# Another SBUF layout, and the last batch's output steps between the thirds of the first expert tiles

**Trace summary.** One profiled execution on the slowest core, in us unless ns is written; L12 is line 12 of the kernel. 1 busy time (PEld: TensorE's weight loads), 2 busy tenths in 40 slices (PEclk: granted clock), 3 DMA queues, 4 the chain that ended last, 5 costly groups with the idle time before them and its releaser, 6 DMA issues.

```text
span 566.3 us, 10081 instructions
## 1 busy us (share of the span) xinstructions
PE 497.4 (88%) x3514; PEld 359.1 (63%) x3514; DVE 327.7 (58%) x738; ACT 179.4 (32%) x374; POOL 220.5 (39%) x235
## 2 busy tenths in 40 slices
PE   3959697999998989989986599799999999999990
PEld 1432353456554655546534488799999999999980
DVE  4358664875889776788256356855444453544420
ACT  1330153765566645755751311010110101011100
POOL 3320010221342265145418604764544445156542
PEclk9985597999999998999996689899999999999995
DMA  8299644724556091929267403754444344635321
GB/s 290 100 160 213 153 109 60 143 34 100 70 116 96 32 188 59 140 75 363 97 230 248 130 21 60 174 93 78 69 74 72 70 75 69 198 62 85 55 39 19
DMA packets 48177, 64.00 MB, mean 113 GB/s; under 512 B 5364, under 2 KB 38332, under 8 KB 48096
## 3 DMA queue, kind: packets, MB, share of 16 engines
q1 hardware_dynamic: 39104, 48.88, 36.4%
q0 software_dynamic: 9024, 14.47, 15.1%
HBM read 44.05 MB, written 21.39 MB: 116 GB/s over the span
## 4 chain that ended last, share of the span: by engine, by line
PE 48%; DMA 21%; issue 10%; DVE 10%; POOL 4%; SPq 3%; ACT 2%; DVEq 0%; POOLq 0%; ACTq 0%
PE mx L854 17%; DMA out<-xs,arena 9%; PE st L864 6%; DMA arena<-split_dram 6%; PE pv L975 5%; PE mx L931 4%; PE st L958 3%; SPq L531 3%; PE misc L910 3%; DMA split_dram<-arena 3%; PE mx L935 2%; PE misc L997 2%; DMA out<-sum_dram 2%; DVE row_max L1254 1%; PE st L962 1%
## 5 line engine op out<-in xcount | busy, mean ns | idle before, releaser
L854 PE MATMUL mx<-arena 128*128 128x128 f32 x1248 | 157.0, 281 | 8.8 <-DVE arena L1158 8.8
L854 PEld LDWEIGHTS mx<-arena 128*128 128x128 f32 x1248 | 152.6, 197 | 12.1 <-DVE arena L1158 10.4
L1254 DVE TENSOR_REDUCE row_max<-mx 128x1 f32<-128x512 f32 (+3 forms) x176 | 108.3, 637 | 42.4 <-PE mx L935 40.6
L776 ACT ACTIVATE arena<-st 128x512 f32<-128x512 f32 (+1 forms) x176 | 92.7, 555 | 55.6 <-PE st L962 53.2
L1164 DVE TENSOR_TENSOR arena<-arena,mx 128x512 f32<-128x512 f32 x39 | 26.8, 687 | 106.9 <-PE mx L854 106.9
L931 PE MATMUL mx<-arena 96*128 96x128 bf16 (+3 forms) x256 | 70.1, 332 | 21.1 <-DMA arena<-split_dram 15.9
L725 ACT ACTIVATE arena<-mx 128x512 f32<-128x512 f32 x39 | 23.3, 597 | 200.7 <-PE mx L854 200.7
L864 PE MATMUL st<-arena 128*128 x312 | 73.9, 380 | 0.9 <-DVE xs L1180 0.9
L650 POOL DMA_INDIRECT sum_dram<-xs,arena x26 | 41.4, 1593 | 75.4 <-DVE xs L1180 74.8
L958 PE MATMUL st<-arena 99*128 99x512 bf16 (+3 forms) x256 | 63.0, 307 | 0.0
L931 PEld LDWEIGHTS mx<-arena 96*128 96x128 bf16 x256 | 22.6, 104 | 63.7 <-DVE row_max L1254 27.5
(11 more groups left out here) (178 smaller groups left out, 537.1 us busy)
## 6 DMA issues: line engine op xcount, KB each, us to landing
arena<-split_dram SPq DMA_DIRECT2D x96, 128.0 KB, 6.0
arena<-w SPq DMA_DIRECT2D x24, 512.0 KB, 8.7
split_dram<-arena SPq DMA_DIRECT2D x16, 384.0 KB, 2.3
arena<-routed_dram SPq DMA_DIRECT2D x39, 129.5 KB, 2.1
xs<-x SPq DMA_DIRECT2D x4, 512.0 KB, 8.8
sum_dram<-xs SPq DMA_DIRECT2D x4, 512.0 KB, 10.1
arena<-wmod SPq DMA_DIRECT2D x3, 512.0 KB, 6.4
mods<-mod_dram SPq DMA_DIRECT2D x1, 1536.0 KB, 8.6
```

Of the source, the lines that this page charges most:

```text
L776: act.activation(probs[k][:, h0:h0 + nh, :], src, ACT.Exp).then_inc(exp_done, 1)
L854: ins = pe.matmul(bank[:, i * P:(i + 1) * P], up_w[k % 2][:, which, j, i * P:(i + 1) * P], xg_cols[:, j, :], start=(i == 0 and j == 0), st ...
L1254: dve.tensor_reduce(row_max[:, u % 2, i, h0:h0 + nh], mx[f % 2][:, 0:nh * w].rearrange("p (h s) -> p h s", h=nh), AX_X, ALU.max).then_inc( ...
```

**Starting point.**

| what | value |
| --- | --- |
| time, median of 3 runs | 570.66 us (568.32 to 572.77) |
| the profiled execution's own time | 568.03 us |
| span of its profile | 566.3 us |
| mean granted TensorE clock | 0.923 of full speed |
| TensorE matmul busy | 497.4 us (88%) |
| VectorE, ScalarE, GpSimd busy | 327.7, 179.4, 220.5 us |

**Task.**

```python
mod = (silu(c) @ wmod).reshape(4, 6, 1, 256)
sa, ca, ga, sb, cb, gb = ...                       # six rows per sequence; ga, gb kept at 0.25 or more in size
h = layernorm(x) * (1 + ca) + sa
x = x + ga * (causal_attention(h, 16 heads of 16) @ Wo.T)
h = layernorm(x) * (1 + cb) + sb
probs = softmax(h @ gate_w)                        # 8 experts
w, idx = top_k(probs, 2)
y = sum over the two experts of w * (silu(h @ w1[e]) * (h @ w3[e])) @ w2[e]
x = x + gb * y
```

**Modification.** Batch 3's back steps no longer stand ahead of tile 0: the first three do, the other 21 are put in pairs behind the thirds of the first tiles ("tile": gate product, "tile_up": up product, "tile_down": the previous tile's down product), and behind them the eleven parts of batch 3's routing, one to a third. Batch 2's back steps lie wholly in unit 6, its routing and its table in units 6.8 to 7.65. All of the experts' weights are fetched in units 6 and 7; for that the layout of SBUF is another (input rows and modulation of batches 0 to 2, q, k and v weights now lie in the arena and are overwritten by weights; the tiles' row ring lies where a z buffer was). The first group has 11 tiles instead of 12 and the last 14 instead of 13; the row ring has 7 places instead of 8, and rows are fetched 4 tiles ahead instead of 6.

```diff
-FIRST, LAST = 12, 13
+FIRST, LAST = 11, 14
-XG_RING, Y_RING, GB_RING = 8, 6, 4
-AHEAD = 6
+XG_RING, Y_RING, GB_RING = 7, 6, 4
+AHEAD = 4
...
-    "first_tiles": ((-0.066, 0.603), None),
-    "last": ((0.4, 1.197), (1, 1)),
+    "back_2": (0.11, 0.78),
+    "route_2": ((0.8, 0.82), (0.82, 1.05), (1.08, 1.1), (1.1, 1.14), (1.15, 1.4), (1.4, 1.65)),
...
+def back_steps(tiles):
+    kinds = ("z_rows", "z_cols", "out_rows", "norm2", "h2_cols", "router")
+    return [(kinds[n - j], t) for n in range(len(tiles) - 1 + len(kinds)) for j, t in enumerate(tiles)
+            if 0 <= n - j < len(kinds)]
...
-        if s >= 2:
+        if 2 <= s < UNITS:
             b, half = (s - 2) // 2, s % 2
             first = b * TT + 2 * half
...
+            if b < B - 2:
+                spread(s, "back", back_steps((first, first + 1)))
+            elif half == 0:
+                spread(s, WHEN["back_2"], back_steps(range(first, first + TT)))
...
-        if s == UNITS:
-            spread(s, "first_tiles", [("counts", 0), ("table", 0)])
-            spread(s, (0.1, 0.1), [("weights", e) for e in (6, 7)])
+        if s == UNITS - 2:
+            b = B - 2
+            gate, choose, rank, tiles, early, late = WHEN["route_2"]
+            spread(s, gate, [("gate", b)])
+            spread(s, choose, [("choose", b, n) for n in range(4)])
+            spread(s, rank, [("rank", b)])
+            spread(s, tiles, [("counts", 0), ("table", 0)])
+            spread(s, early, scatters(b)[:TT])
+            spread(s, late, scatters(b)[TT:])
...
         if s == UNITS - 2:
-            spread(s, (0, 0), [("weights", e) for e in range(EARLY, 4)])
+            spread(s, (0, 0), [("weights", e) for e in (1, 2, 3, 5)])
         if s == UNITS - 1:
-            spread(s, (0, 0), [("weights", e) for e in range(4, 6)])
+            spread(s, (0, 0), [("weights", e) for e in (6, 7, 4)])
     b = B - 1
+    back = back_steps(range(b * TT, (b + 1) * TT))
+    route = [[("gate", b)], [("choose", b, 0)], [("choose", b, 1)], [("choose", b, 2)], [("choose", b, 3)],
+             [("counts", 1), ("rank", b)], scatters(b)[:TT], [("table", 1)], scatters(b)[TT:], [("fill",)], [("table", 2)]]
+    beside = [back[n:n + 2] for n in range(3, len(back), 2)] + route
+    tiles = back[:3]
+    for k in range(TILES):
+        for part in ("tile", "tile_up", "tile_down"):
+            tiles += [(part, k)] + (beside.pop(0) if beside else [])
     return ([("norm_stats", 0), ("norm_rows", 0), ("h_cols", 0, 0), ("h_cols", 0, 1), ("constants", 0)] +
-            [step for *_, step in sorted(timed)] +
-            [("gate", b), ("tile", 0), ("choose", b, 0), ("choose", b, 1), ("tile", 1),
-             ("choose", b, 2), ("choose", b, 3), ("tile", 2), ("counts", 1), ("rank", b), ("tile", 3)] +
-            scatters(b)[:TT] + [("tile", 4)] + scatters(b)[TT:] + [("table", 1), ("fill",), ("tile", 5), ("table", 2)] +
-            [("tile", k) for k in range(6, TILES)])
+            [step for *_, step in sorted(timed)] + tiles)
...
-                    if e < 4:
+                    if e in (1, 2, 3):
                         sp.wait_ge(pv_done, 4 * (GROUPS - 4))
-                    elif e < 6:
-                        sp.wait_ge(pv_done, 4 * (GROUPS - 2))
+                    elif e == 5:
+                        sp.wait_ge(h2_ready, 2 * TT)
+                        sp.wait_ge(st_filled, SLOTS * (GROUPS - 4))
+                    elif e < 8 and e != 4:
+                        sp.wait_ge(st_filled, SLOTS * (GROUPS - 2))
                     else:
-                        sp.wait_ge(pv_done, 4 * GROUPS)
+                        sp.wait_ge(x1_stored, 16 * B)
+                        sp.wait_ge(xn2_ready, (B - 1) * TT)
                     load_weights(e, last_w_loaded)
...
                         for i in range(TT):
                             sp.wait_ge(scattered[i], 16 * 2 * (B - 1))
-                        sp.wait_ge(pv_done, 4 * GROUPS)
+                        wait_filled(sp, ("z_rows", (B - 1) * TT - 1))
                         for k in range(AHEAD):
                             load_rows(k)
...
+                if k == FIRST:
+                    pool.wait_ge(x1_stored, 16 * (B + 1))
```

More of the change, by code:

```diff
@@ L134, in attention_steps @@
             spread(s, "h_cols", [("h_cols", b, 0), ("h_cols", b, 1)])
-        if s >= 2:
+        if 2 <= s < UNITS:
             b, half = (s - 2) // 2, s % 2
             first = b * TT + 2 * half
[L138 to L148, removed]
+            if b < B - 2:
+                spread(s, "back", back_steps((first, first + 1)))
+            elif half == 0:
+                spread(s, WHEN["back_2"], back_steps(range(first, first + TT)))
+        if s in (4, 6):
             b = s // 2 - 2
@@ L225, in build @@
         sum_dram = nc.dram_tensor("sum_dram", [N + P, D], F32)
-        arena = sb("arena", [P, EARLY * WCOLS + 28160 + TT * D + 4 * T])
+        arena = sb("arena", [P, 40448])
         weights = arena[:, 0:E * WCOLS].rearrange("p (e n) -> p e n", e=E)
@@ L242, in build @@
         v_rows = [scratch(TT * NH * 32).rearrange("p (i h d) -> p i h d", i=TT, h=NH)]
+        wqk_sb = scratch(2 * DK * D).rearrange("p (w j n) -> p w j n", w=2, j=DK)
+        wv_sb = scratch(DK * D).rearrange("p (j n) -> p j n", j=DK)
+        xs_early = scratch((NT - TT) * D).rearrange("p (t d) -> p t d", t=NT - TT)
+        mods_early = scratch(2 * 3 * D).rearrange("p (b m d) -> p b m d", b=2, m=3)
         stacks = [[scratch(HU * T // 2).bitcast(BF16).rearrange("p (h t) -> p h t", h=HU) for _ in range(2)]
@@ L247, in build @@
         k_stack = [stacks[turns.index(i)][1] for i in range(STACKS)]
+        free_late = place[0] - 2 * HU * T // 2
         probs_all = scratch(HG * (512 + 384 + 256 + 128))
@@ L260, in build @@
         mod_rows = probs_all[0:B, DK * 6 * D:DK * 6 * D + 6 * D]
-        place[0] = E * WCOLS
-        xg = [scratch(ROW) for _ in range(XG_RING)]
+        xg = [z_all[0][:, i * ROW:(i + 1) * ROW] for i in range(XG_RING)]
+        place[0] = free_late
         xg_cols = scratch(D).rearrange("p (j t) -> p j t", j=DK)
@@ L266, in build @@
         hidden = [scratch(F).rearrange("p (j t) -> p j t", j=FK) for _ in range(2)]
+        y_rows = [scratch(D) for _ in range(Y_RING)]
+        gb_rows = [scratch(D) for _ in range(GB_RING)]
         up_w = [scratch(W2).rearrange("p (c j f) -> p c j f", c=2, j=DK) for _ in range(2)]
-        xs = sb("xs", [P, NT, D])
-        wqk_sb = sb("wqk_sb", [P, 2, DK, D])
-        wv_sb = sb("wv_sb", [P, DK, D])
+        xs_late = sb("xs_late", [P, TT, D])
+        mods_late = sb("mods_late", [P, 2, 3, D])
         wo_sb = sb("wo_sb", [P, DK, D])
@@ L274, in build @@
         gate_sb = sb("gate_sb", [P, DK, E])
-        mods = sb("mods", [P, B, 3, D])
         mod_cols = sb("mod_cols", [P, 4, B])
@@ L316, in build @@
         tags = sb("tags", [P, NT, TAGS], I32)
-        y_rows = [xs[:, i, :] for i in range(Y_RING)]
-        gb_rows = [xs[:, Y_RING + i, :] for i in range(GB_RING)]
         null_rows = sb("null_rows", [P, ROW])
@@ L439, in wait_evacuated, with xs_of, mods_of @@
             eng.wait_ge(act_evac if who == "act" else dve_evac, count)
+        def xs_of(b):
+            return xs_early[:, b * TT:(b + 1) * TT, :] if b < B - 1 else xs_late[:, :, :]
+        def mods_of(b):
+            return mods_early[:, b] if b < 2 else mods_late[:, b - 2]
         def stack_turn(u):
@@ L449, in _ @@
             xv = x.rearrange("b (i p) d -> b p i d", p=P)
-            sp.dma_start(xs[:, 0:TT, :], xv[0]).then_inc(x_loaded[0], 16)
+            sp.dma_start(xs_of(0), xv[0]).then_inc(x_loaded[0], 16)
             wmod_cols = wmod.rearrange("(j p) n -> p j n", p=P)
@@ L454, in _ @@
                 sp.dma_start(wqk_sb[:, n], w.rearrange("(j p) n -> p j n", p=P)).then_inc(attn_w_loaded, 16)
-            sp.dma_start(wv_sb[:, :, :], wv.rearrange("(j p) n -> p j n", p=P)).then_inc(attn_w_loaded, 16)
+            sp.dma_start(wv_sb, wv.rearrange("(j p) n -> p j n", p=P)).then_inc(attn_w_loaded, 16)
             sp.dma_start(wo_sb[:, :, :], wo.rearrange("(j p) n -> p j n", p=P)).then_inc(attn_w_loaded, 16)
@@ L460, in _ @@
             for b in range(1, B):
-                sp.dma_start(xs[:, b * TT:(b + 1) * TT, :], xv[b]).then_inc(x_loaded[b], 16)
+                sp.dma_start(xs_of(b), xv[b]).then_inc(x_loaded[b], 16)
             def load_weights(e, done):
@@ L512, in _ @@
                     sp.wait_ge(mod_stored, 16)
-                    sp.dma_start(mods[:, :, :, :].rearrange("p b m d -> p b (m d)"),
-                                 mod_dram[:, 2 * D:5 * D].partition_broadcast(P)).then_inc(mods_loaded, 16)
+                    for n, half in enumerate((mods_early, mods_late[:, :, :, :])):
+                        sp.dma_start(half.rearrange("p b m d -> p b (m d)"),
+                                     mod_dram[2 * n:2 * n + 2, 2 * D:5 * D].partition_broadcast(P)).then_inc(mods_loaded, 16)
                 if key[0] == "split":
```

(51 more changed lines are left out.)

**Effect.** Slower: a run takes 1.1% more time than it did.

The changed kernel takes 574.61 us (median of 18 runs, 569.90 to 577.28), the kernel before 569.59 us beside it (18 runs, 564.89 to 573.64). The medians differ by 5.0 us, or 0.9%; the ratio on record, worked out from the single runs, is 1.0106, with a 95% interval of 1.0079 to 1.0134, so the kernel became slower. Medians in this document are of all runs, ratios leave out runs in a second, slower state of the chip. The profile's span grew from 566.3 to 575.3 us.

What follows compares the result with a forecast made beforehand. It took TensorE as always busy in the steady tiles, waiting for VectorE in the first, and a row-store chain as the end. Minus 23, plus 10, 2 and 1 gave minus 10 to 13 us: 558 us, range 549 to 566.

Steps and rivals of the forecast that it cites:

- the gap behind attention: From attention's end to tile 0: three back steps and two weight copies remain, 6 us instead of 29.4, minus 23.
- The last term: Units 6 and 7, attention's last two: batch 2's routing and the two late experts fall there, allowed 1 us.
- The tiles: First seven tiles: batch 3's back work costs TensorE plus 10 us; stalls for VectorE become 11 to 13, plus 2.
- One reading behind it: Tiles 0 to 6 before the change: 9.6 us more than seven steady tiles, mostly waits for VectorE, 8.8 us.
- The end: Row stores behind the output copy: 14 instead of 13, about 4.9 us each; moves with the tiles, keeping the gain.
- The other side: Slower case, 573 us: back-step waits in every third, clock at half, shorter row ring stalling tiles; slower given 0.07.

**Why the prediction was wrong.**

The forecast was 558 us, 2% faster; the kernel became slower, 574.61 us against 569.59 (medians; the ratio on record is 1.0106). The sum had four terms: minus 23 us in the gap behind attention, plus 10 for work moved into the first tiles, plus 2 for stalls there, and plus 1 for what moves into units 6 and 7, the last two of attention's eight. They add up to minus 10; 558 us took nearly 13 off. The last term failed: the two units took 52.63 us instead of 41.35, which is 11.3 us and not 1.

**The failing step.** The prediction counted batch 2's routing and the two late experts as what falls into units 6 and 7, and put at nothing, without a reason, the third thing that the diff does there: it packs batch 2's 24 back steps (output projection, second norm and router of four blocks of 128 rows) between 6.12 and 6.77 of the list of steps, in which unit 6 stands at 6 to 7, where the kernel before spread them from 6.14 to 7.23. That packing is the main cause of the slower time. With only those steps packed the same way, in the kernel before, the two units took 52.08 us and the kernel 578.14 us, 9.6 us slower than before. With those steps back at their old places in the changed kernel, batch 2's routing behind them and one expert fetched later, the two units took 42.45 us and the kernel 565.39 us, faster than before by 3.2 us (ratio 0.9924).

**Why packing costs that much.** Unit 6 had no room: before, TensorE was busy 25.43 of its 25.99 us. In the packed order four blocks' norms meet the eight scatters of batch 1 (they carry its normed rows to a table in DRAM), which read the buffer that the norms overwrite and are issued by GpSimd, the engine that also finishes each norm. The trace shows VectorE waiting 6.1 us for scatters; before, it waited for none there. TensorE, behind them, idled 6.3 us more in the two units and was busy 5.0 us longer with the same 337 products, at a granted clock of 0.87 instead of 0.96. Taking away one form of the collision at a time did little: with the scatters ahead of the steps the two units took 53.70 us, because TensorE then waited 5.1 us for GpSimd's scaled weights behind the eight scatters; with a buffer of its own for batch 2, 50.91 us; with that buffer and the scatters behind the steps, 46.52 us. So up to 6 of the 11 us are scatters and back steps in each other's way on GpSimd and in the buffer; in these last two runs, of one execution each, one expert's weights were also fetched later, and that part is not separated. The other 5.2 us remain with no scatter in the way of a back step: TensorE idled 5.0 us instead of 1.6, and was busy 41.53 us instead of 39.72 (granted clock 0.93 instead of 0.96). 2.5 us of that idle time are one wait for GpSimd's end of a norm. That the denser row of handovers causes this rest is argued from these rows and was not isolated.

The Trainium skill, "Perfetto Trace Analysis", section "DMA Instruction — SWDGE (GPSIMD)", says that the profile ends a DMA instruction of GpSimd when its descriptors are written, not when the data has moved. The trace agrees: a scatter that is 0.96 us on GpSimd, begun at 266.68 us, held VectorE until 273.13 us. Whoever prices a scatter by its row on GpSimd misses what an engine that waits for its landing pays.

**The gap behind attention**, in which batch 3's back steps used to stand, was put at 6 us instead of 29.4, minus 23. It became 7.79 us instead of 30.41: minus 22.6. This mechanism and its size were right.

**The tiles** were put at plus 12 us, 10 for the back work of batch 3 and 2 for stalls. 25 tiles took 173.5 us after and 26 tiles 163.5 before; with 5.5 us for the tile of difference, that is plus 15.5. Tiles 0 to 6 took 61.53 us instead of 48.14, with TensorE busy 51.38 us instead of 43.21: the work was put at 10 us and added 8.2. The idle time grew by 5.2 us, from 4.9 to 10.2, where 2 had been put, and tile 7 took 7.42 us instead of 5.5, at a granted clock of 0.77. This is the second miss, 3.5 us net. One reading behind it was wrong: the prediction took most of the 9.6 us that these seven tiles lost before as waits for VectorE, 8.8 us; 3.9 of those lie ahead of tile 0, so 4.9 us were waits, and 4.7 us were longer busy time at a granted clock of 0.88. These waits stayed (5.4 us after), and the back steps brought 4.1 us of their own.

**The end** was said to move with the tiles. It did: one tile fewer ahead of the copy (5.5 us) and one store more behind it (5.0 us) cancel.

**The other side** that was named was 573 us: each pair of back steps waits for another engine between the thirds of the tiles, and the shorter ring of row buffers stalls the tiles behind the copy to the output. That it lies near the measured time is luck. The waits of the back steps did come, but cost 4.1 us; and the ring stalled nothing: from tile 8 to the copy TensorE was busy 104.56 us of 104.56, and behind the copy it waited once, 0.9 us, as in the kernel before.

**What the traces overstate.** 5.3 us of the 9.0 us between the spans arise before unit 6, where both kernels run the same steps. In eight profiles, before, after and six experiments, that point was reached between 251.52 and 258.01 us: with the new layout as early as 251.52, and at 255.67 us in the old layout with only batch 2's later steps moved. So variation from run to run is enough to explain it, and the layout need not. The profiled executions also lie on opposite sides of their medians: 577.08 us for the changed kernel, 2.5 above, and 568.03 us for the kernel before, 1.6 below. Without the stretch before unit 6 the terms give plus 3.7 us (11.3 - 22.6 + 10.0 + 5.0), against 5.0 us between the medians; the rest, one or two us, is open.

**What to carry to other kernels.**

A step list gains nothing by moving work earlier into a stretch whose limiting engine is already full: price every step that the diff moves, the quiet ones too, at the place where it lands. Before steps are packed more densely, follow each buffer that they overwrite and each in-order engine that they share with work that is still draining from the batch before; where both a buffer and an engine are shared, freeing one may, as here, only move the wait to the other. And a term that is right in itself (here 22.6 us gained behind attention) says nothing of the sum until the units ahead of it have been compared mark by mark.

**What the runs showed of the hardware.**

An indirect scatter of 128 rows occupied GpSimd about 1 us (0.96 to 1.09 in the changed kernel) and came every 1.27 us when eight stood in a row, 10 us in all. From issue to landing one took 6.35 us while expert weights were being fetched and the DMA engines moved 376 GB/s, and another 3.20 us later in the same unit, at 128 GB/s. With the weights moved out of the first group of unit 6 (36 GB/s there) that group still took 26.77 us instead of 28.96, and with the back steps spread again it took 17.53 us with the DMA engines full, so full DMA engines lengthen such a collision here, but do not make it.
